# Top-8 attention stage of a graph network: the closing elu and residual moved into the stage, and the key parts of the first head made partly beside its picks

## The edit

The diff has two parts.

The closing of a group moves into the stage. Behind its last pass, `mix(G)` now writes `low` = min(o, 0). ScalarE takes Exp of it at tile 5G+8, and VectorE runs `close(G)` at the same tile: max(o, 0) + x and then + low - 1, in two passes over 125x160. SP loads the group's part of `x_rows` two groups ahead (`load_x`) and stores the closed group straight to the kernel's output. `finish`, `y_rows` and their loads are gone.

`make_ready` is done for 18 blocks ahead of the first tile (`EARLY`), and for the other 7 behind the picks of tiles 0 to 6 of the first head, one a tile. PE waits for a block by a semaphore `ct_ready`. Each block is now worked in 4 chunks of 782 columns with three instructions each (two scalar passes and an add of two f16 operands), with a `scratch` of its own. `junk`, into which ScalarE's sign is written, has half its width, so each sign is made in two halves with two sums, which `ranks` adds.

```diff
-        junk = sb("junk", [P, N], F16)
+        JW = (N + 1) // 2
+        junk = sb("junk", [P, JW], F16)
...
-        scratch = key[0][:, 0:(N + 1) // 2].bitcast(F16)[:, 0:N]
-        rho, rank = sb("rho", [P, HEADS * NT], F32), sb("rank", [P, NT], F32)
+        SW = (N + 3) // 4
+        scratch = sb("scratch", [P, SW], F16)
+        EARLY = 18
+        xg, low = [sb(f"xg{u}", [P, GT, HC], F32) for u in range(2)], sb("low", [P, GT, HC], F32)
+        rho, rank = sb("rho", [P, 2, HEADS * NT], F32), sb("rank", [P, NT], F32)
...
+            def load_x(G):
+                sp.dma_start(xg[G % 2][:], part(t["x"], G)).then_inc(x_in[G % 2], 16)
 
             load_row(0)
             load_row(1)
-            y = rows(t["y"]).rearrange("p i (g c) -> p i g c", c=HC)
+            load_x(0)
+            load_x(1)
             for G in range(GROUPS_ALL):
                 g, grp = divmod(G, NG)
                 if grp == NG - 1 and g + 2 < HEADS:
                     load_row(g + 2)
-                sp.wait_ge(o_ready, G + 1)
+                sp.wait_ge(closed, G + 1)
                 if G:
                     sp.wait_ge(o_stored, 16 * G)
-                sp.dma_start(y[:, grp * GT:(grp + 1) * GT, g, :], o[G % 2][:]).then_inc(o_stored, 16)
+                sp.dma_start(part(out, G), o[G % 2][:]).then_inc(o_stored, 16)
+                if G + 2 < GROUPS_ALL:
+                    load_x(G + 2)
...
+                if g == 0:
+                    pe.wait_ge(ct_ready, u + 1)
...
-                nc.scalar.activation(junk[:], row[0:P, :], ACT.Sign, bias=keep["aj"][:, h, j:j + 1], scale=-1.0,
-                                     accum_out=rho[:, at:at + 1]).then_inc(signs, 1)
+                for k, c, n in ((0, 0, JW), (1, JW, N - JW)):
+                    if at + k:
+                        act.wait_ge(signs, 2 * at + k)
+                    nc.scalar.activation(junk[:, 0:n], row[0:P, c:c + n], ACT.Sign, bias=keep["aj"][:, h, j:j + 1], scale=-1.0,
+                                         accum_out=rho[:, k, at:at + 1]).then_inc(signs, 1)
...
+                    if T == min(GT * G + 8, TILES_ALL - 1):
+                        act.wait_ge(low_ready, G + 1)
+                        nc.scalar.activation(low[:], low[:], ACT.Exp).then_inc(el_ready, 1)
...
             def make_ready(s):
-                c = CT[:, s * N:(s + 1) * N]
-                link(v.tensor_scalar(scratch, c, 0.0, ABSENT, ALU.is_equal, ALU.mult))
-                link(v.scalar_tensor_tensor(out=c, in0=c, scalar=float(TOP), in1=scratch, op0=ALU.min, op1=ALU.add))
+                for c0 in range(0, N, SW):
+                    n = min(SW, N - c0)
+                    c = CT[:, s * N + c0:s * N + c0 + n]
+                    v.tensor_scalar(scratch[:, 0:n], c, 0.0, ABSENT, ALU.is_equal, ALU.mult)
+                    link(v.tensor_scalar(c, c, float(TOP), None, ALU.min))
+                    last = v.tensor_tensor(c, c, scratch[:, 0:n], ALU.add)
+                    if c0 + n < N:
+                        link(last)
+                last.then_inc(ct_ready, 1)
+                dve.wait_ge(ct_ready, s + 1)
...
+                v.tensor_scalar(low[:], o[G % 2][:], 0.0, None, ALU.min).then_inc(low_ready, 1)
+
+            def close(G):
+                dve.wait_ge(x_in[G % 2], 16 * (G // 2 + 1))
+                dve.wait_ge(el_ready, G + 1)
+                og = o[G % 2][:]
+                link(v.scalar_tensor_tensor(out=og, in0=og, scalar=0.0, in1=xg[G % 2][:], op0=ALU.max, op1=ALU.add))
+                v.scalar_tensor_tensor(out=og, in0=low[:], scalar=-1.0, in1=og, op0=ALU.add, op1=ALU.add).then_inc(closed, 1)
 
-            for s in range(NT):
+            for s in range(EARLY):
                 make_ready(s)
...
+                    if T == min(GT * G + 8, TILES_ALL - 1):
+                        close(G)
+                if g == 0 and EARLY + u < NT:
+                    make_ready(EARLY + u)
...
-def finish(nc, t, a, out):
...
-        top_attention(nc, t, a, keep)
-    finish(nc, t, a, out)
+        top_attention(nc, t, a, keep, out)
```

More of the change, by code:

```diff
@@ L1564, in _, with top_attention @@
                     each(g, 9, 4, second_product)
-def top_attention(nc, t, a, keep):
+def top_attention(nc, t, a, keep, out):
     with ExitStack() as ctx:
@@ L1601, in top_attention @@
                              "mixed", "z_ready", "e_ready", "o_ready", "o_stored"))
+        ct_ready, low_ready, el_ready, closed = (sem(n) for n in ("ct_ready", "low_ready", "el_ready", "closed"))
+        x_in = [sem(f"x_in{u}") for u in range(2)]
         gathered = [sem(f"gathered{u}") for u in range(2)]
@@ L1612, in load_row, with part @@
                 if h:
-                    sp.wait_ge(signs, NT * h)
+                    sp.wait_ge(signs, 2 * NT * h)
                 sp.dma_start(row[:], t["aj"][h * N:(h + 1) * N].partition_broadcast(EP)).then_inc(row_in, 16)
+            def part(ap, G):
+                g, grp = divmod(G, NG)
+                return rows(ap).rearrange("p i (g c) -> p i g c", c=HC)[:, grp * GT:(grp + 1) * GT, g, :]
+            def load_x(G):
+                sp.dma_start(xg[G % 2][:], part(t["x"], G)).then_inc(x_in[G % 2], 16)
             load_row(0)
             load_row(1)
-            y = rows(t["y"]).rearrange("p i (g c) -> p i g c", c=HC)
+            load_x(0)
+            load_x(1)
             for G in range(GROUPS_ALL):
@@ L1663, in sign @@
                     act.wait_ge(row_in, 16 * (h + 1))
-                if at:
-                    act.wait_ge(signs, at)
-                nc.scalar.activation(junk[:], row[0:P, :], ACT.Sign, bias=keep["aj"][:, h, j:j + 1], scale=-1.0,
-                                     accum_out=rho[:, at:at + 1]).then_inc(signs, 1)
+                for k, c, n in ((0, 0, JW), (1, JW, N - JW)):
[3 more added lines that the diff above has]
+                                         accum_out=rho[:, k, at:at + 1]).then_inc(signs, 1)
             for j in range(NT):
@@ L1695, in make_ready @@
             def make_ready(s):
-                c = CT[:, s * N:(s + 1) * N]
-                link(v.tensor_scalar(scratch, c, 0.0, ABSENT, ALU.is_equal, ALU.mult))
-                link(v.scalar_tensor_tensor(out=c, in0=c, scalar=float(TOP), in1=scratch, op0=ALU.min, op1=ALU.add))
+                for c0 in range(0, N, SW):
[8 more added lines that the diff above has]
+                dve.wait_ge(ct_ready, s + 1)
             def ranks(g):
-                dve.wait_ge(signs, NT * (g + 1))
-                link(v.tensor_scalar(rank[:], rho[:, g * NT:(g + 1) * NT], 0.5, None, ALU.mult))
+                dve.wait_ge(signs, 2 * NT * (g + 1))
+                link(v.tensor_tensor(rank[:], rho[:, 0, g * NT:(g + 1) * NT], rho[:, 1, g * NT:(g + 1) * NT], ALU.add))
+                link(v.tensor_scalar(rank[:], rank[:], 0.5, None, ALU.mult))
                 link(v.tensor_scalar(rank[:], rank[:], ROUND, None, ALU.add))
@@ L1815, in program @@
         "P": dram("P_rows", (N, D), F32), "Q": dram("Q_parts", (3, N + 3 * WD, D), BF16), "wq": dram("feature_weights", (27, D), BF16),
-        "x": dram("x_rows", (N, D), F32), "h": dram("h_rows", (N, D), F32), "y": dram("y_rows", (N, D), F32), "b12": dram("target_bounds", (2 * NT, P), F32),
+        "x": dram("x_rows", (N, D), F32), "h": dram("h_rows", (N, D), F32), "b12": dram("target_bounds", (2 * NT, P), F32),
         "ext": dram("edge_sums", (EXT, N), F32), "tab": dram("head_rows", (HEADS * N, RW), F32),
```

## The computation

```python
h = jnp.maximum(_layernorm(x, axis=-1), 0.0)
x = x + _L3_gnn_ref(h, L3_gnn_W, L3_gnn_att, edge_index)
...
h = (x @ W).reshape(N, H, C)                      # 4 heads of 32 features
loops = jnp.arange(N, dtype=edge_index.dtype)     # every node also points at itself
...
e = jnp.einsum('ehc,hc->eh', x_i, a_i) + jnp.einsum('ehc,hc->eh', x_j, a_j)
e = jax.nn.leaky_relu(e, negative_slope=0.2)
mask = ...                                        # of each row, the 8 edges of largest e, per head
...
alpha = ez / denom[row]                           # softmax over the edges kept
out = jax.ops.segment_sum(alpha[:, :, None] * x_j, row, num_segments=N)
out = out.reshape(N, H * C)
return jax.nn.elu(out)
```

## Baseline

| what | us |
|---|---|
| median of the runs shown | 4261.82 |
| lowest and highest of 3 | 4253.56, 4262.52 |
| the profiled execution, its own time | 4265.28 |
| span of its profile | 4263.5 |
| VectorE busy in the span | 2915.1 |
| GpSimd busy in the span | 1923.1 |
| ScalarE busy in the span | 1704.7 |
| PE busy in the span | 2706.6 |

### Its profile

How to read it: one execution, slowest core, us unless ns; L and a number is a source line. 1 busy time by engine, 2 the same in 40 slices (tenths; PEclk the granted TensorE clock), 3 DMA queues, 4 the chain that set the end, 5 groups by cost and what they waited for, 6 DMA issues and landing times. The chain is left out here.

```text
span 4263.5 us, 63372 instructions
## 1 busy us (share of the span) xinstructions
PE 2706.6 (63%) x16143; PEld 1845.0 (43%) x16144; DVE 2915.1 (68%) x5824; ACT 1704.7 (40%) x3613; POOL 1923.1 (45%) x1636
## 2 busy tenths in 40 slices
PE   2688888888888763999998088078134444444440
PEld 1355454555545421777776078067112222222220
DVE  3687777777777732222223898899888888888882
ACT  4344444444444432111111056046755555554320
POOL 0688888888888710000000000100037777777772
PEclk6799999999989975999999599599566666666665
DMA  5332222223222221000000000011111111111111
GB/s 128 85 83 80 76 77 80 77 77 83 78 76 79 65 69 40 1 1 1 1 7 27 0 25 10 14 31 22 25 22 15 30 15 15 30 15 15 15 15 51
DMA packets 219332, 176.18 MB, mean 41 GB/s; under 512 B 100346, under 2 KB 196858, under 8 KB 218673
## 3 DMA queue, kind: packets, MB, share of 16 engines
q1 hardware_dynamic: 148749, 96.37, 8.3%
q0 software_dynamic: 50688, 65.00, 7.6%
q10 hardware_dynamic: 19748, 13.01, 1.2%
HBM read 146.74 MB, written 27.50 MB: 41 GB/s over the span
## 5 line engine op out<-in xcount | busy, mean ns | idle before, releaser
L503 POOL DMA_INDIRECT B_pg<-P_rows,src x784 | 1113.2, 1420 | 357.3 <-issue 206.8
L1637 POOL DMA_INDIRECT F_got<-head_rows,F_index x800 | 762.2, 953 | 729.0 <-DVE F_index L1759 445.7
L1652 PE MATMUL F_psK<-counts_T,ident 125*125 125x447 f16 (+1 forms) x700 | 351.0, 501 | 693.8 <-ACT F_key L1677 509.9
L1071 PE MATMUL D_psB<-D_parts,counts_T 125*125 125x384 bf16 x3125 | 570.7, 329 | 1.4 <-DVE D_parts L1152 1.4
L1256 POOL PARTITION_ALL_REDUCE E_one<-E_one x2 | 0.7, 364 | 1129.9 <-issue 807.6
L1652 PEld LDWEIGHTS F_psK<-counts_T,ident 125*125 125x125 f16 x700 | 131.1, 187 | 836.2 <-ACT F_key L1677 593.9
L636 PE MATMUL B_psC<-B_hot_m,B_hot_lo 128*128 128x325 f16 (+1 forms) x2560 | 487.8, 318 | 2.4 <-DVE B_hot_d L543 2.2
L1071 PEld LDWEIGHTS D_psB<-D_parts,counts_T 125*125 125x125 f16 x3125 | 408.1, 136 | 83.5 <-DVE D_parts L1152 2.8
L1677 ACT COPY F_key<-F_psK 125x447 f32<-125x447 f32 (+1 forms) x700 | 316.0, 571 | 247.7 <-DVE F_found L1757 158.5
L645 PE MATMUL B_psG<-B_msg,B_hot_d 128*25 128x145 f32 x2560 | 404.8, 303 | 4.3 <-ACT B_sums L580 4.3
L541 DVE TENSOR_SCALAR B_hot_m<-iota_key,B_rel 128x626 f16<-128x626 f16 x1280 | 403.4, 376 | 0.0
(11 more groups left out here) (295 smaller groups left out, 4068.5 us busy)
## 6 DMA issues: line engine op xcount, KB each, us to landing
B_place<-edge_targets SPq DMA_DIRECT2D x80, 300.0 KB
F_got<-head_rows,F_index POOLq DMA_INDIRECT x800, 2.4
B_pg<-P_rows,src POOLq DMA_INDIRECT x784
B_attr<-in_edge_attr SPq DMA_DIRECT2D x80, 128.0 KB
B_hT<-feature_parts SPq DMA_DIRECT2D x320, 27.0 KB
F_row<-a_j SPq DMA_DIRECT2D x4, 1562.5 KB
B_qw<-Q_parts SPq DMA_DIRECT2D x240, 25.0 KB
E_row<-target_bounds SPq DMA_DIRECT2D x10, 546.9 KB
```

The lines of the kernel that those rows point to most:

```text
L503: nc.gpsimd.indirect_dma_start(out=pg[:, c % RING, q, :], out_offset=None, in_=t["P"], in_offset=bass.IndirectOffsetOnAxis(ap=keep["src"][ ...
L1071: last = nc.tensor.matmul(to[0:P, 0:SP3], CT[:, s * N + i * P:s * N + (i + 1) * P], parts[l % 2][:, s, :], start=s == 0, stop=s == NT - 1)
L1637: nc.gpsimd.indirect_dma_start(out=got[G % 2][:, (T % GT) * TOP + i, :], out_offset=None, in_=t["tab"], in_offset=bass.IndirectOffsetOnAxi ...
L1652: nc.tensor.matmul(psK[:, q, 0:w], keep["ident16"], CT[:, u * N + c:u * N + c + w], start=True, stop=False)
```

## Expected

GpSimd's gathers were taken to bound the stage: 56.3 us saved at the end, 17.4 won at the start, 20.5 lost to late blocks, so −53.2 from 4261.82 gives 4209 us; range 4198 to 4228.

## On the chip

The kernel now needs 1.4% less time.

The median goes from 4262.17 us (4253.56 to 4267.33) to 4200.95 us (4189.74 to 4213.45): ratio 0.9859, 95% interval 0.9826 to 0.9892, four runs of each. The forecast was 4209 us, in a range of 4198 to 4228.

The account below looks back on a forecast made before the run.

Parts of the forecast that it names:

- The end: Behind the last gather: finish's loads, passes and store go, a short close and store replace them; 56.3 us saved.
- the piece added for the time behind the landing: At the end, after the last store: 0.9 us, added to 3.1 us for the store with its block.
- The start: Ahead of the first MAX8: 18 chunked blocks of 5.2 us and half-width signs bring it 17.4 us earlier.
- The seven late blocks: Behind tiles 0 to 6: VectorE's 12.65 us a tile exceeds GpSimd's 10.47, so 20.5 us are lost.
- The 0.4 us for collisions: In each tile with a late block: 0.4 us added for VectorE's passes colliding with GpSimd, 12.25 to 12.65 us.
- The cover of the close: In the other 19 groups: VectorE's 9.3 us wait for gathers hides the close; without it 20 us lost.
- rival (c): ScalarE's wait for low delays what is queued behind it; costs more than the end saves from 12.1 us a group; chance 0.03.
- Rival (a): In the blocks: the f16 add runs one element at a time, 0.97 us, blocks 6.8; 4248 us; chance 0.09.
- Rival (b): Behind tiles 0 to 6: GpSimd stands still for each late block, 15.7 us a tile; 4224 us; chance 0.12.
- One sign that the prediction named for being wrong: In the first head: GpSimd calls above 1.2 us would show the forecast wrong.
- The sum: Whole kernel: 56.3 us saved, 3.1 added, a change of −53.2 makes the median 4209 us; chance 0.76.

Follow-up runs that it names:

- e1: Changed kernel with only the closing moved: all 25 old unchunked blocks ahead of the first tile, signs in halves; 4189.85 us, ratio 0.9864 to before.
- e9: The edit of e1 on the changed kernel once more, on the same chip as e8 and e10; 4184.73 us, ratio 0.9869 to before.
- e6: e4 with 22 early blocks, each in three passes over 3125 columns, and the first head's signs whole; 4173.91 us, ratio 0.9801 to before.
- e8: The changed kernel again without an edit, on the same chip as e9 and e10; 4197.28 us, ratio 0.9878 to before.
- e7: Changed kernel with 48 added passes over low in every close; one run, 4368.09 us.
- e4: Changed kernel with its seven late blocks put into VectorE's waits ahead of weigh at tiles 6, 11, 16 and 21; 4171.69 us, ratio 0.9816 to before.
- e5: Changed kernel with twelve added passes over low in every close; 4205.91 us, ratio 0.9869 to before.
- e10: The edit of e6 on the changed kernel once more, on the same chip as e8 and e9; 4161.54 us, ratio 0.9805 to before.

## Looking back

### Why the prediction was right, step by step

**The end: right.** 56.3 us were forecast; the stretch behind the last gather is 57.1 us shorter in after, and the whole stage is 55.8 us shorter in e1 and 56.6 in e9. The close takes 1.55 us behind mix's end (4206.94 to 4208.49), forecast 1.5. The last store with the block's end was put at 3.1 + 0.9; from the close's end to the end of the span it took 3.1 us. That term was 0.9 us too long, as much as the piece added for the time behind the landing. The 3.1 us of before held the block's end already, so that piece seems to have been counted twice; no run shows it apart.

**The start: right.** Forecast 17.4 us sooner; by the stage's own start it is 17.1 (122.3 to 105.2). The block was put at 5.2 and took 5.11, the add at 0.57 and took 0.568. ScalarE came last, as worked out, by 2.26 us and not by 0.3. That the dense add takes about half the time in 16 bits is what the Trainium skill's page "VectorE: DVE Perf Modes" (The perf-mode tier table) has for tensor_tensor, and the trace agrees: 0.568 us for 782 columns, and 1.79 for 3125 in e6, where 3200 columns of f32 took 3.49.

**The seven late blocks: right, one term too big.** A tile with a block was put at 12.65 us; MAX8 to MAX8 it took 12.36 for the first (3121.55 to 3133.91) and 12.16 for the next (to 3146.07). The 0.4 us for collisions was hardly there. Holes of 18.1 us came where 20.5 were forecast, in tiles 1 to 8 as said; seven times 0.4 us is about the difference. The last gather came 5.2 us later than before, 4.5 of it by the stage's own start; forecast 3.1. The difference is in the gathers themselves: their calls took 768.5 us against 762.2 before. In e8 they took 764.3, and the last gather comes 0.6 us later than before by stage. So it doesn't repeat.

**The cover of the close: right in sign, mis-sized.** The 9.3 us a group was 157.5 / 17, and one of these waits, 23.8 us, is that behind the last tile, in which nothing can be hidden for GpSimd's sake. Without it there were (157.5 − 23.8) / 19 = 7.0 us, and e7 measured 6.3 beside the close. Nor does each group have such a wait: the earlier trace rows count 17 for 20 groups, and the three without lie where a head changes, as they do in after. The group behind each of them waits less (5.2 to 6.4 us in after, in place of 7.5 to 8.9), and GpSimd shows no hole. So the cover is a sum over groups, and not one for each. The close, of 1 us, is well inside. But the point at which rival (c) decides was wrong with it: it is at 6.3 + 52.6 / 19 = 9.1 us a group, not at 12.1.

**Rival (a)** falls with the add at 0.568 us. **Rival (b)** falls: GpSimd's calls beside back-to-back f16 passes took 0.95 to 0.98 us, but for one call at the start of each late block, 1.08 to 1.30 in after; and at a new place the same passes make no hole (e4). By the Trainium skill's "SBUF — State Buffer" (Who interferes with whom) scalar passes in the two-port modes lock GpSimd out; for these passes the trace does not agree, but for that one call a block, and the measurement decides. One sign that the prediction named for being wrong did come: six calls above 1.2 us in the first head, where before has none, 1.30 three times at a block's start and the others beside mix's pass with two inputs. The sign was set too low: the 72 calls of tiles 0 to 8 took 70.6 us in all against 68.2 before, where (b) needs 5.2 us more in each of seven tiles. **Rival (c)** did not happen: VectorE waited for ScalarE's low once, 0.5 us, behind the last tile, and for ScalarE's keys four times, 23.8 us in all, as before (4 times, 22.5).

**The sum.** The stage became 52.6 us shorter in the profile of after and 56.4 in that of e8, forecast 53.2. The median fell by 61, that of e8 beside its own before by 50.4. So the 8 us by which the median lies below the forecast look like the spread between runs; nothing shows a further effect. That 4200.95 lies inside the range owes something to luck: the lower end of 4198 does not come out of the sums that are given (the lowest is 4200, and 8 us below the forecast is 4201).

**Where my expectations of the experiments missed.** e7 was to cost 90 to 140 us and cost 172: its passes took 0.304 us in place of 0.28, 23 us in all, and the cover was 6.3 us a group in place of some 7, 13 us in 19 groups. e5 was to be 3 to 8 us longer by stage; it is 7.8 beside after, but 11.6 beside e8. e6's stage missed by 2 to 3 us, 1.5 of them as a whole sign took 3.08 us and not 3.02. e10 was to be about 30 us under the changed kernel; by stage it is 25.

### What to carry to other kernels

In this kernel, work moved from ahead of a pipeline into it cost nothing only in the places where its engine already waited for what the pipeline's bound delivers: behind the first tiles seven blocks cost 18 us of holes, ahead of weigh the same blocks cost none. Before a wait is counted as cover, take out the one behind the last tile, and ask for each of the others whether the bounding engine is still ahead then. And price the form that the moved work has to take: four chunks of three passes cost 5.11 us a block, three whole passes 3.72 and the two of before 4.46; the chunks ate what the move had won.

### What had not been expected of the hardware

The time ahead of the stage varies far more than the stage. The rows of one line in the edge loop (min/median/max ns, first and last start in us), of after and then of e9:

```profile
L645 PE MATMUL B_psG<-B_msg,B_hot_d x2560: 284/287/448, 150.6 to 1487.5; 128*25 128x145 f32 x197
```

```profile
L645 PE MATMUL B_psG<-B_msg,B_hot_d x2560: 284/287/448, 147.3 to 1459.5; 128*25 128x145 f32 x197
```

The code of that loop is the same in both, and its end differs by 28 us; from there to the start of the stage all profiles agree within 4 us. A difference of ten microseconds in a later stage is lost in this, between single runs; the stage's own length repeats within 4 us (after and e8) or better. The pages of the profiles tell where the 28 us are, in the loop's gathers on GpSimd, again of after and then of e9:

```profile
L503 POOL DMA_INDIRECT B_pg<-P_rows,src x784 | 1108.9, 1414 | 361.5 <-issue 202.4
```

```profile
L503 POOL DMA_INDIRECT B_pg<-P_rows,src x784 | 1083.5, 1382 | 358.9 <-issue 205.4
```

The calls differ by 25.4 us and the gaps between them by 2.6. Over all twelve profiles the calls take 1083.5 to 1113.2 us, and the shorter they are, the sooner the loop ends, but for differences of 2 us. Why the same calls take longer in one execution than in another was not tried and stays open.

The meeting of VectorE and GpSimd cost VectorE more than expected and GpSimd less. The 48 short f32 passes of 160 columns that e7 adds to a close were 10% longer beside the gathers (14.66 against 13.30 us). By the line's row (min/median/max ns) most of these passes are not slowed at all:

```profile
L1786 DVE TENSOR_SCALAR F_low<-F_low x960: 243/244/430, 3212.3 to 4361.7; 125x160 f32<-125x160 f32 x192
```

Taken one by one, 168 of the 960 are longer than 0.30 us. Of the 166 gather calls that lie wholly inside such a run of passes, 165 have one of these long passes beside them, mostly begun some 0.6 us into the call; passes in GpSimd's gaps of over 1.5 us take 0.244 us on average. The gathers beside the f16 passes of the blocks were 2 to 4% longer (0.96 to 0.98 against 0.945 us in e4), but for the one at a block's start.
